# Lower filter halves on one engine, slots innermost, respaced loads and a shorter split product

### What does this kernel compute?

```python
def _L0_conv_ref(x, h0, numerators, denumerator):        # _L3_conv_ref is the same
    a = jnp.pad(denumerator, ((0, 0), (0, 0), (1, 0), (1, 0)), constant_values=1.0)
    b = jnp.pad(numerators, ((0, 0), (0, 0), (0, 0), (1, 0), (1, 0)), constant_values=0.0)
    H_truncated = jnp.fft.rfft2(b, s=(l1, l2)) / jnp.fft.rfft2(a, s=(l1, l2))
    h_truncated = jnp.fft.irfft2(H_truncated, s=(l1, l2))
    H_full = h0 + jnp.fft.rfft2(h_truncated, s=(2 * l1, 2 * l2))[0]
    X = jnp.fft.rfft2(x, s=(2 * l1, 2 * l2), axes=(-3, -2))
    Y = jnp.einsum('...hwi,ijhw->...hwj', X, H_full)
    return jnp.fft.irfft2(Y, s=(2 * l1, 2 * l2), axes=(-3, -2))[..., :l1, :l2, :]
...
x = x + _L0_conv_ref(_gn(x), ...)      # _gn: group norm
x = x + _L1_conv_ref(_gn(x), ...)      # patch attention
x = x + _L2_conv_ref(_gn(x), ...)      # 3x3 convolution
x = x + _L3_conv_ref(_gn(x), ...)
```

### Which lines change?

There are four edits. The lower half of the filters in `convolve` is made by ScalarE alone (before: the negated part by ScalarE, the copied part by VectorE). `stage`, and with it the layout of the stored and loaded filters, has the four slots innermost instead of the sixteen lag blocks, so ScalarE writes runs of four neighbouring elements instead of single elements 64 bytes apart, and the special slot of the first group becomes every fourth element. The loads of a ring place wait for the points 0, 1, 2, 4, 5, 6, 8, 9 of a group instead of 0 to 7. In `to_slots` the middle matmul of the split product covers only the 128 columns of the odd frequencies instead of all 256.

```diff
--- before.py
+++ after.py
@@ -162,7 +162,7 @@
         nyq = sb("nyq", [128, 2, PAIRS])
         spec = sb("spec", [L, 2, 2, PAIRS, FW])
         lags = sb("lags", [128, 2, 2, L // LAGS, C, LAGS], R32)
-        stage = sb("stage", [128, 2, GROUPS, 4, 4, KB])
+        stage = sb("stage", [128, 2, GROUPS, 4, KB, 4])
         ab = [ps(f"ab{k}", [128, 4, 2, 2, PAIRS]) for k in range(2)]
         mid = [ps(f"mid{k}", [128, 4, 128]) for k in range(2)]
         far = [ps(f"far{k}", [128, GROUPS, 2, 8]) for k in range(2)]
...
@@ -279,8 +279,10 @@
                 nc.tensor.wait_ge(lags_low, q * 16 + u // 2 + 8)
             nc.tensor.wait_ge(far_out[u % 2], q * KB + u // 2 + 1)
             for j in range(2):
-                mm = split_product(nc.tensor, far[u % 2][:, :, j], [lags[:, m, j, 2 * (KB - 1 - kb):2 * (KB - kb)].rearrange("p k i l -> p (k i l)") for m in range(2)],
-                                   [respread[:, m] for m in range(2)], True, True)
+                high, low = (lags[:, m, j, 2 * (KB - 1 - kb):2 * (KB - kb)].rearrange("p k i l -> p (k i l)") for m in range(2))
+                nc.tensor.matmul(far[u % 2][:, :, j], high, respread[:, 0], start=True, stop=False)
+                nc.tensor.matmul(far[u % 2][:, GROUPS // 2:, j], high, respread[:, 1, 128:], start=False, stop=False)
+                mm = nc.tensor.matmul(far[u % 2][:, :, j], low, respread[:, 0], start=False, stop=True)
             mm.then_inc(far_ready, 1)
 
         @block.tensor
...
-                nc.scalar.activation(stage[:, jp, :, :, :, kb], far[u % 2][:].rearrange("p g j (c s) -> p g (j c) s", c=2),
+                nc.scalar.activation(stage[:, jp, :, :, kb, :], far[u % 2][:].rearrange("p g j (c s) -> p g (j c) s", c=2),
                                      ACT.Copy).then_inc(far_out[u % 2], 1)
             for k in range(2):
                 act.sem_inc(far_out[k], 1)
@@ -599,6 +601,7 @@
     N_BATCHES = GROUPS // RING
     RUN = B * ROW - LAGS
     POINTS, HALVES_DONE = 12, 8
+    SPREAD = (0, 1, 2, 4, 5, 6, 8, 9)
     EVEN, ODD, SUM = range(3)
     with ExitStack() as ctx:
         sb, ps, sem = allocators(nc, ctx, tag)
...
@@ -642,7 +645,10 @@
 
         def filters_of(k, phases, lower, column, first):
 
-            return filt[64 * lower:64 * lower + 64, k, phases, :, column, KB * first:4 * KB].rearrange("p h j n -> p (h j) n")
+            some = filt[64 * lower:64 * lower + 64, k, phases, :, column]
+            if first:
+                return some.rearrange("p h j (n s) -> p (h j) n s", s=4)[:, :, :, 1:4]
+            return some.rearrange("p h j n -> p (h j) n")
 
         @block.sync
         def _(sp):
@@ -651,13 +657,13 @@
                     piece(sp, k, k, m)
             for m in range(8):
                 if m:
-                    sp.wait_ge(progress, m)
+                    sp.wait_ge(progress, SPREAD[m])
                 piece(sp, 2, 2, m)
                 piece(sp, 3, 3, m)
             with sp.Fori(1, N_BATCHES) as n:
                 for k in range(RING):
                     for m in range(8):
-                        sp.wait_ge(progress, POINTS * (RING * (n - 1) + k + 1) + m)
+                        sp.wait_ge(progress, POINTS * (RING * (n - 1) + k + 1) + SPREAD[m])
                         piece(sp, RING * n + k, k, m)
 
         @block.tensor
...
-                            filt[:, k, phase, :, :, KB * s + kb].rearrange("p j c -> p (j c)"),
+                            filt[:, k, phase, :, :, 4 * kb + s].rearrange("p j c -> p (j c)"),
                             rows[:, :, 0:HALF - LAGS * kb], start=kb == 0, stop=kb == KB - 1)
                     if kb % 4 == 3:
                         mm.then_inc(progress, 1)
 
             def group(n, k):
                 pe.wait_ge(rows_in[k], 64 * (n + 1))
-                pe.wait_ge(negated, 2 * (RING * n + k) + 1)
-                pe.wait_ge(copied, 2 * (RING * n + k) + 1)
+                pe.wait_ge(turned, 2 * (RING * n + k) + 1)
                 if isinstance(n, int) and n == 0:
                     if k == 0:
                         pe.wait_ge(cleared, 2)
...
@@ -714,14 +718,6 @@
 
         @block.vector
         def _(dve):
-            def copy(n, k):
-
-                first = isinstance(n, int) and n == 0 and k == 0
-                dve.wait_ge(filt_in[k], 64 * (n + 1))
-                nc.vector.tensor_copy(filters_of(k, slice(EVEN, SUM), 1, 1, first), filters_of(k, slice(EVEN, SUM), 0, 0, first)).then_inc(copied, 1)
-                dve.wait_ge(filt_summed, RING * n + k + 1)
-                nc.vector.tensor_copy(filters_of(k, slice(SUM, 3), 1, 1, first), filters_of(k, slice(SUM, 3), 0, 0, first)).then_inc(copied, 1)
-
             def drain(n, k):
                 dve.wait_ge(odd_out, RING * n + k + 1)
                 nc.vector.tensor_tensor(both[:, k % 2], acc_of(k, EVEN), odd[:, k % 2, :, 1:], ALU.add).then_inc(both_ready, 1)
@@ -737,37 +733,35 @@
 
                 dve.wait_ge(filt_in[0], 64)
                 dve.wait_ge(filt_summed, 1)
-                nc.vector.tensor_copy(filt[64:128, 0, :, :, 1, 0:KB], filt[0:64, 0, :, :, 1, 0:KB]).then_inc(cleared, 1)
-                nc.vector.memset(filt[64:128, 0, :, :, 0, 0:KB], 0.0)
+                slot = [[filt[64 * lower:64 * lower + 64, 0, :, :, c].rearrange("p h j (n s) -> p (h j) n s", s=4)[:, :, :, 0]
+                         for c in range(2)] for lower in range(2)]
+                nc.vector.tensor_copy(slot[1][1], slot[0][1]).then_inc(cleared, 1)
+                nc.vector.memset(slot[1][0], 0.0)
                 dve.wait_ge(cleared, 1)
-                nc.vector.memset(filt[0:64, 0, :, :, 1, 0:KB], 0.0).then_inc(cleared, 1)
+                nc.vector.memset(slot[0][1], 0.0).then_inc(cleared, 1)
 
             nc.vector.memset(odd[:, :, :, 0:1], 0.0)
             dc_and_nyquist()
-            for k in range(2):
-                copy(0, k)
             with dve.Fori(0, N_BATCHES - 1) as n:
                 for k in range(RING):
                     drain(n, k)
-                    copy(*ahead(n, k))
                     finish(n, k)
             for k in range(RING):
                 drain(N_BATCHES - 1, k)
-                if k < 2:
-                    copy(N_BATCHES - 1, k + 2)
                 finish(N_BATCHES - 1, k)
 
         @block.scalar
         def _(act):
-            def negate(n, k):
+            def lower_half(n, k):
 
                 first = isinstance(n, int) and n == 0 and k == 0
                 act.wait_ge(filt_in[k], 64 * (n + 1))
-                nc.scalar.activation(filters_of(k, slice(EVEN, SUM), 1, 0, first), filters_of(k, slice(EVEN, SUM), 0, 1, first),
-                                     ACT.Copy, scale=-1.0).then_inc(negated, 1)
-                act.wait_ge(filt_summed, RING * n + k + 1)
-                nc.scalar.activation(filters_of(k, slice(SUM, 3), 1, 0, first), filters_of(k, slice(SUM, 3), 0, 1, first),
-                                     ACT.Copy, scale=-1.0).then_inc(negated, 1)
+                for phases in (slice(EVEN, SUM), slice(SUM, 3)):
+                    if phases.start == SUM:
+                        act.wait_ge(filt_summed, RING * n + k + 1)
+                    nc.scalar.activation(filters_of(k, phases, 1, 0, first), filters_of(k, phases, 0, 1, first), ACT.Copy, scale=-1.0)
+                    nc.scalar.activation(filters_of(k, phases, 1, 1, first), filters_of(k, phases, 0, 0, first),
+                                         ACT.Copy).then_inc(turned, 1)
 
             def move_odd(n, k):
                 act.wait_ge(progress, POINTS * (RING * n + k) + HALVES_DONE)
...
```

More of the change, by code:

```diff
@@ L212, in store @@
                 sp.dma_start(scratch["filters"][at, :, q, jp].rearrange("g p n -> p g n"),
-                             stage[:, jp, at].rearrange("p g m s k -> p g (m s k)")).then_inc(stored[jp], 16)
+                             stage[:, jp, at].rearrange("p g m k s -> p g (m k s)")).then_inc(stored[jp], 16)
             def step(q):
@@ L613, in convolve @@
         rows_in = [sem(f"rows_in{k}") for k in range(RING)]
-        filt_summed, rows_summed, negated, copied, cleared = (sem(n) for n in (
-            "filt_summed", "rows_summed", "negated", "copied", "cleared"))
+        filt_summed, rows_summed, turned, cleared = (sem(n) for n in (
+            "filt_summed", "rows_summed", "turned", "cleared"))
         progress, odd_out, both_ready, acc_out = (sem(n) for n in ("progress", "odd_out", "both_ready", "acc_out"))
@@ L688, in group @@
                 product(k, ODD)
-                pe.wait_ge(negated, 2 * (RING * n + k) + 2)
-                pe.wait_ge(copied, 2 * (RING * n + k) + 2)
+                pe.wait_ge(turned, 2 * (RING * n + k) + 2)
                 pe.wait_ge(rows_summed, RING * n + k + 1)
@@ L784, in _ @@
             for k in range(2):
-                negate(0, k)
+                lower_half(0, k)
             with act.Fori(0, N_BATCHES - 1) as n:
@@ L788, in _ @@
                     move_odd(n, k)
```

(4 more changed lines are left out.)

### Where does the old version spend its time?

The page is one execution under the profiler, slowest core; times in us unless marked ns, Lnnn a source line. Parts: engine busy times, 40 slices in busy tenths (PEclk is TensorE's granted clock), DMA queues, the critical chain, the costliest instruction groups (busy, mean ns, idle before and its releaser), DMA issues. The chain is left out here.

```text
span 3997.0 us, 94879 instructions
## 1 busy us (share of the span) xinstructions
PE 3479.5 (87%) x40648; PEld 2852.5 (71%) x40648; DVE 1974.4 (49%) x1959; ACT 1585.3 (40%) x1687; POOL 1463.1 (37%) x1130
## 2 busy tenths in 40 slices
PE   8999999866888949999889989999989896588887
PEld 8888888845877846777577766777568773388776
DVE  7665655433656533434444453343454444466662
ACT  2665656632222215555344444555444430222210
POOL 7665655305544303434234003343234000164440
PEclk9999999988999979999999999999999998799998
DMA  2344444367655472112121442122111434755555
GB/s 68 112 133 130 135 129 130 123 189 187 174 169 160 122 197 86 61 65 84 43 84 53 131 113 85 63 84 84 43 63 63 114 102 73 177 175 170 173 163 151
DMA packets 278467, 465.75 MB, mean 117 GB/s; under 512 B 36186, under 2 KB 115300, under 8 KB 276716
## 3 DMA queue, kind: packets, MB, share of 16 engines
q1 hardware_dynamic: 266332, 439.43, 37.6%
q10 hardware_dynamic: 11792, 21.12, 1.5%
HBM read 343.03 MB, written 114.29 MB: 114 GB/s over the span
## 5 line engine op out<-in xcount | busy, mean ns | idle before, releaser
L669 PE MATMUL c_acc<-c_shifted,c_filt 128*32 128x256 f32 (+7 forms) x16384 | 556.1, 295 | 124.8 <-DVE c_filt L721 65.0
L669 PEld LDWEIGHTS c_acc<-c_shifted,c_filt 128*32 128x32 f32 x16384 | 504.8, 141 | 174.6 <-issue 149.5
L704 POOL TENSOR_TENSOR c_filt<-c_filt 64x2048 f32<-64x2048 f32 x64 | 312.2, 4878 | 748.2 <-DMA c_filt<-filters_dram 748.2
L242 PE MATMUL f_ab<-f_taps_ab,f_table 65*128 (+1 forms) x2080 | 297.9, 304 | 18.2 <-DMA f_table<-const_taps 8.1
L721 DVE COPY c_filt<-c_filt 64x2048 f32<-64x2048 f32 (+1 forms) x64 | 303.8, 4747 | 4.2 <-DMA c_filt<-filters_dram 3.3
L774 ACT ACTIVATE c_odd<-c_acc 128x256 f32<-128x256 f32 x64 | 24.6, 385 | 708.1 <-PE c_acc L669 708.1
L242 PEld LDWEIGHTS f_ab<-f_taps_ab,f_table 65*128 65x128 f32 x2080 | 279.5, 216 | 30.7 <-issue 22.0
L1335 POOL TENSOR_TENSOR v_normed<-store,rstds 128x512 f32<-128x512 f32 x64 | 164.0, 2581 | 275.8 <-ACT v_affine L1354 181.3
L344 ACT ACTIVATE f_stage<-f_far 128x512 f32<-128x512 f32 x256 | 256.9, 1078 | 16.9 <-PE f_far L134 9.1
L1184 POOL TENSOR_TENSOR sums<-sums,store 128x512 f32<-128x512 f32 x64 | 176.7, 2761 | 230.9 <-DVE store L1127 230.9
L132 PE MATMUL q_acc_q<-xn,q_w_q 128*128 128x512 f32 x512 | 204.3, 399 | 39.2 <-DVE xn L127 39.2
(11 more groups left out here) (187 smaller groups left out, 8846.0 us busy)
## 6 DMA issues: line engine op xcount, KB each, us to landing
c_shifted<-spectrum_dram SPq DMA_DIRECT2D x256, 270.0 KB, 4.7
filters_dram<-f_stage SPq DMA_DIRECT2D x128, 512.0 KB, 4.0
c_filt<-filters_dram SPq DMA_DIRECT2D x256, 256.0 KB
raw_weights<-in_L_conv_Wk SPq DMA_DIRECT2D x16, 2048.0 KB, 8.6
raw_weights<-in_L_conv_Wv SPq DMA_DIRECT2D x16, 2048.0 KB, 8.6
o_raw<-in_L_conv_Wout SPq DMA_DIRECT2D x128, 256.0 KB, 3.6
f_table<-const_taps SPq DMA_DIRECT2D x120, 260.0 KB
raw_weights<-in_L_conv_Wq SPq DMA_DIRECT2D x15, 2048.0 KB, 8.6
```

Source lines behind the costliest of these rows:

```text
L242: mm = nc.tensor.matmul(ab[blk % 2][:, k, part], table[:, blk % 2, k, part], taps_ab[:, q], start=True, stop=True)
L669: mm = nc.tensor.matmul(acc[k % 2][phase][32 * s:32 * s + 32, 0:B, LAGS * kb:HALF], filt[:, k, phase, :, :, KB * s + kb].rearrange("p j c ...
L704: nc.gpsimd.tensor_tensor(filt[0:64, k, SUM], filt[0:64, k, EVEN], filt[0:64, k, ODD], ALU.add).then_inc(filt_summed, 1)
```

### What were the times without the change?

| | |
|---|---|
| time, median of 3 (range) | 4007.76 us (3996.08 to 4008.71) |
| the profiled execution, its own time | 3998.87 us |
| its span | 3997.0 us |
| mean granted TensorE clock | 0.945 |
| busy: PE, PEld, DVE, ACT, POOL | 87%, 71%, 49%, 40%, 37% |
| `build_filters` in the span | 0 to about 840 us |
| the two `convolve` stages | about 911 to 1400 us and 3455 to 3940 us |

### Faster or slower?

The edit saved 1.2% of the run time.

| | before | changed |
|---|---|---|
| median of 4 runs (range) | 4003.82 us (3996.08 to 4008.71) | 3956.91 us (3946.53 to 3962.51) |
| ratio, 95% interval | | 0.9882 (0.9854 to 0.9910) |
| span of the profiled execution | 3997.0 us | 3960.7 us |
| busy: PE, PEld, DVE, ACT, POOL | 87%, 71%, 49%, 40%, 37% | 89%, 74%, 38%, 45%, 38% |

The kernel is 47 us faster by the medians, 36 us by the two profiled spans: the profiled execution of the changed kernel was the slowest of its four (3962.5 us), that of before was among its fastest (3998.9 us). The forecast was 3922 us, with a range of 3880 to 3955.

A forecast was written before the change was run, and what follows sets the result against it. ScalarE's staging was taken to bound build_filters' slot units, then one buffer's round. Units 59 + 13 = 72 us, plus 14 us at convolve's starts, make 86 us: 4007.8 to 3922 us, range 3880 to 3955.

The forecast's parts named there:

- The slot units of `build_filters` with their shorter product: In build_filters, faster staging saves 59 us and the halved middle matmul 13 us more, together 72 us.
- The `convolve` stages were to stay as they were: In convolve, the sum counts only the earlier starts, 14 us, and no other gain or loss.
- The staging gets as fast as ScalarE's other copy with runs of four (597 ns).: In build_filters, ScalarE's staging falls from 1082 to about 600 ns, like its copy into lags.
- That saves 0.23 us on each of 256 units, 59 us.: In build_filters, a slot unit falls from about 1.04 to 0.81 us, on 256 units 59 us.
- the steady round of two buffers: In build_filters, one PSUM buffer's round (matmuls, staging, hand-over) sets the pace: 1.62 us for two units, 0.81 each.
- The halved middle matmul takes 0.05 us off twice a unit, 13 us.: In build_filters, it takes up to 0.05 us off two places, 0.05 per unit in the two-unit round, 13 us.
- Each start of `convolve` is 7 us earlier.: At convolve's start TensorE no longer waits for VectorE's lower-half copy: 7 us per layer, 14 us in all.
- Lower halves are made two groups ahead, so moving them saves nothing later.: Later in the convolve stage the lower halves are not waited for, so moving them to ScalarE saves nothing.
- The respaced loads count for nothing.: In convolve, the loads moved to other points of a group are counted at no gain.
- The rival, in which the staging stays at 1.08 us and a short matmul costs 0.3 us,: In build_filters, a unit takes about 1.2 us and the kernel about 4035 us; chance of slower 0.02.

The follow-up runs named there:

- second measurement of the old stages: The kernel before with only the middle matmul of the split product shortened, which touches nothing in convolve; 4013.7 us against 4011.8, ratio 1.0006.

### Why the prediction missed

The outcome, 47 us faster by the medians instead of the forecast 86, has one main cause on either side. The gain is that ScalarE's staging in `build_filters` fell from 1.06 to 0.60 us, which with the layout alone was worth 43 us. The loss is that the same layout puts the filters of four slots 4 bytes apart, and TensorE, which loads the weights of four slots side by side, then gets them slower: the mean weight load in `convolve` rose from 140 to 168 ns and TensorE's busy time by 23 us a stage. The prediction did not have this term at all. Reading the weights from the old places, 64 bytes apart, in the changed kernel, with nothing else altered, brought the median load back from 164 to 136 ns and the busy time from 428 to 403 us a stage.

By the two profiled spans the gain was 36 us, 50 short of the forecast, and two steps of the prediction account for 47 of them. The slot units of `build_filters` with their shorter product were to give 72 us and gave 45, which is 27 short. The `convolve` stages were to stay as they were and took 20 us more together. The starts were 3.5 us short.

- **The staging gets as fast as ScalarE's other copy with runs of four (597 ns).** Right: 599 ns by the median.
- **That saves 0.23 us on each of 256 units, 59 us.** The mechanism held and the count did not: with the layout alone `build_filters` took 43 us less. The prediction took the steady round of two buffers for every unit, but the 32 units of a quarter come in eight blocks of 3 to 6, and a block begins with both buffers free. From a block's first matmul to its last matmul's start, blocks of 3, 4, 5 and 6 units got shorter by 0.46, 0.66, 0.92 and 1.14 us: 0.23 us for every unit but one of a block. That is 24 of 32 units, or 192 x 0.23 = 44 us. In a block of three the second unit starts 0.80 us behind the first instead of 0.83, and only the third gains, 1.02 us behind the second instead of 1.46. The trace of before pointed that way, since TensorE waited for the staging 91 times and not 256:

```profile
PE f_far L132 <- ACT f_stage L344: 43.3, 91, 0.7
```

- **The halved middle matmul takes 0.05 us off twice a unit, 13 us.** Wrong. By itself it changed the time by a ratio of 1.0006 (0.9991 to 1.0020). Each matmul has its own load of 128 columns of weights, the loads start 0.12 us apart, and a matmul of 128 columns instead of 256 leaves that pace as it is.
- **Each start of `convolve` is 7 us earlier.** Right in kind: 5.9 and 4.6 us, 10.5 together instead of 14. VectorE's copy of every fourth element took 2.9 us instead of 2.6, and the last clearing began 0.79 us after the one before it had ended instead of 0.20. Neither is in the prediction's sum.
- **Lower halves are made two groups ahead, so moving them saves nothing later.** It cost something. With this part alone the kernel was 13 us slower (4024.9 against 4011.8 us): TensorE's idle time rose from 55 to 73 us a stage (62 in a second measurement of the old stages) while its busy time stayed at 406. In the changed kernel the cost does not show in the time, but seems to be there: with the copies back on VectorE its stages were as long, with 8 us less of small stalls in each and one wait of 8.7 and 6.7 us for VectorE in exchange.
- **The respaced loads count for nothing.** The prediction put them at nothing without a reason. Alone they made the kernel 36 us faster (3976.3 against 4011.8 us), by less idle time of TensorE in `convolve`, 49 us a stage against 55 and 62 in two measurements without them. Beside the new layout they are worth much less. The changed kernel with the copied half given back to VectorE is the old one with the new layout, the respaced loads and the short product. It took 3971.4 us, against 3985.3 with the new layout alone, with overlapping intervals of the ratios, and the stages took 472 us on average instead of 474. How much they give in the changed kernel itself was not tested.
- **The rival, in which the staging stays at 1.08 us and a short matmul costs 0.3 us,** did not happen in either half.

The parts do not add up in a simple way, and the runs show why. TensorE in `convolve` has two kinds of time: matmuls, and stalls, mostly of 0.2 to 2 us inside groups and of 3.0 to 5.4 us at each of the six turns of its loop (every fourth group). Slower weight loads raised busy time by 27 us a stage (layout alone) while idle time fell from 55 to 42; faster ones in the changed kernel cut 25 us of busy time while idle time rose by 18. So half to three quarters of what the weight loads cost is hidden behind stalls that would be there otherwise.

What are the stalls? The waits view names no engine for most of them, but the trace also records transfers of instructions, packets of 16 KB on a queue of their own (queue, kind: packets, MB, share; kernel before):

```profile
q8 instruction: 291, 4.77, 0.5%
```

Laid beside TensorE's stalls in the two stages of the kernel before, these packets fit closely. All 65 stalls inside the loop's turns (64.8 us) ended 1.1 to 1.7 us after such a packet had landed, where an instant picked at random falls in only 13% of cases. All 65 came at the same places of TensorE's work, 95 to 112 matmul records past a multiple of 128, and in the stages about one packet lands per 128 records. The other 12 stalls (44.8 us) are the loop's turns, and they ended 1.8 to 2.1 us after a landing. The other seven kernels look alike. So TensorE waits there for its own instructions. This is read off the traces; no run changed it alone. The turns cost 42 to 48 us in every kernel. What differs is the small stalls inside: 64.8 us before (77.9 in the second measurement), 48.2 with the respaced loads alone, 102.6 with ScalarE's copies alone. In the last three groups of a stage, where nothing is loaded any more, the stalls are gone (a group takes 11.7 to 11.8 us there against 12 to 15 in most others) although the packets keep coming. How the loads and ScalarE's copies lengthen the small stalls is open.

It is also open why four loads of neighbouring words are slower: the runs show that the places decide, not by what mechanism, and not which distance between 4 and 64 bytes would be enough.

The Trainium skill says in "SBUF — State Buffer", section "SBUF: two separate sides", that TensorE, ScalarE and VectorE's own ports "never wait on anyone". The runs differ: with the weights 4 bytes apart VectorE's addition of a PSUM and an SBUF operand took 465 ns by the median and up to 671, with them 64 bytes apart 425 and at most 426, and nothing but TensorE's reads had changed. The measurement decides.

### What carries over to other kernels?

A layout has two readers: when the writer is given contiguous runs, look up what else walks through the same tile, above all parallel weight loads, and count their durations again. Do not multiply a saving per unit by all units: where units come in blocks that begin with free buffers, here 64 blocks of 3 to 6, one unit of each block gains nothing, and the waits view gives the number of waits. Where an engine is 88% busy and its remaining idle time has no named releaser, look for the landings of its instructions. The timing of the transfers around it is then a lever by itself, but one that shrinks when the engine becomes slower.

### What did the runs show of the hardware?

- Four weight loads of 32 columns, for four column groups side by side: 136 ns by the median where their words lie 64 bytes apart in a partition, 158 to 169 ns, with single ones up to 319, where they lie 4 bytes apart (the successive loads of one slot are then 16 bytes apart instead of 4). While it lasts, the other engines' accesses slow down as well: GpSimd's sum of 64x2048 elements from 4.6 to 5.3 us by the median and 8.1 at most, and single copies of 64x2048 elements on ScalarE from at most 1.94 to as much as 4.96 us.
- ScalarE from PSUM, 128x512 elements of four bytes: 1.06 us into single words 64 bytes apart, 0.60 us into runs of four words.
- Matmuls that each load 128x128 weights go at 0.12 us apiece, for 128 as for 256 columns.
- TensorE stalled in all eight kernels where packets of its instructions landed late: 3.0 to 5.4 us at each of 12 turns of a loop of 768 matmuls, and 0.2 to 3.9 us at 26 to 83 of the about 180 packets between.
- In two kernels with these adjacent weights and VectorE's copies, a group without loads took 12.3 to 12.9 us, and 12.0 to 12.3 us with ScalarE alone, though no copies run in those groups any more. Nothing here explains it.
